# Reordered attention and feed-forward stages, and ternary weights made in the first stage

### Which function is being tuned?

```python
x = _layernorm(x + _L0_attn_ref(x, wq, wk, wv, wo))      # 16 heads, 4 key/value heads, head size 128, rotary, decay mask, no softmax
x = _layernorm(x + _L0_xattn_ref(x, ctx_2048, ...))      # 8 heads over channels, softmax
x = _layernorm(x + _L0_ffn_ref(x, w_gate, w_up, w_down)) # below; hidden size 1024
...
def act_quant(x):
    scale = 127.0 / jnp.clip(jnp.max(jnp.abs(x), axis=-1, keepdims=True), EPS)
    return jnp.clip(jnp.round(x * scale), -128.0, 127.0) / scale
def weight_quant(w):
    scale = jnp.clip(jnp.mean(jnp.abs(w)), EPS)
    return jnp.clip(jnp.round(w / scale), -1.0, 1.0) * scale
def h_bitlinear(x, w):
    return jnp.einsum('bsh,oh->bso', act_quant(fwht(x)), weight_quant(w))
gate = h_bitlinear(x, w_gate)
up = h_bitlinear(x, w_up)
return h_bitlinear(jax.nn.silu(gate) * up, w_down)
```

### What was edited?

The attention turn is reordered: the heads of group 0 come ahead of the value projections, the three shared banks are freed by two semaphores (rotated heads, value tiles) in place of one, the second half of a group's attend moves behind the next group's first scores, and the last turn is written out apart from the loop. The loads are ordered anew and the block that made the constants is merged into the stage. The three feed-forward weights are loaded in this stage, summed by VectorE at the end of turns 0 to 2, and rounded and made -1, 0 or 1 by ScalarE in the last turn, in 24 pieces of 512 columns. The feed-forward is rewritten with every slot written out: the first butterfly level is VectorE's, the rounding of x and the write of the norm are ScalarE's, the copy of x by GpSimd is gone, gp, up and hp are each one tile of 1024 columns instead of two of 512, and h and its transposes have two buffers.

```diff
+HEAD_STEPS = (((0,), (1, 2), (3, 4)),) + (((0, 1, 2), (3,), (4,)),) * 2 + (((), (), ()),)
...
+        head_use = lambda g, j: 5 * g + j + (ST_TILES if g else 0)
+        v_use = lambda t: 5 + t
+
...
             for n, part in enumerate((
-                    ((xT[:, :, 0:ST_TOK], aps["xT"][:, :, 0:ST_TOK]), (wv[:], aps["wvT"])),
-                    ((wk[:], aps["wkT"]), wq_part(0), (cosT[:], aps["rope0"][0]), (sinT[:], aps["rope0"][1])),
-                    (wq_part(1), (decay[:], aps["decay"])),
-                    (wq_part(2), (wo[:], aps["woT"])),
-                    (wq_part(3), (xT[:, :, ST_TOK:], aps["xT"][:, :, ST_TOK:]), (X[:], aps["x"])))):
+                    ((xT[:, :, 0:ST_TOK], aps["xT"][:, :, 0:ST_TOK]), (wk[:], aps["wkT"])),
+                    (wq_part(0),),
+                    ((cosT[:], aps["rope0"][0]), (sinT[:], aps["rope0"][1])),
+                    ((wv[:], aps["wvT"]), wq_part(1)),
+                    ((decay[:], aps["decay"]), wq_part(2), (wo[:], aps["woT"]), wq_part(3)),
+                    ((xT[:, :, ST_TOK:2 * ST_TOK], aps["xT"][:, :, ST_TOK:2 * ST_TOK]), (X[:], aps["x"]),
+                     (xT[:, :, 2 * ST_TOK:], aps["xT"][:, :, 2 * ST_TOK:])))):
                 for dst, src in part:
                     sp.dma_start(dst, src).then_inc(parts[n], 16)
             cross.start(sp)
+            ternary.operands.start(sp)
...
 
-                    pe.wait_ge(proj_free, i * PROJS + (n + 1))
+                    if n < 5 + 3:
+                        pe.wait_ge(rope_free, i * ROPES + (n + 1))
+                    elif n < 5 + ST_TILES + 3:
+                        pe.wait_ge(v_free, i * ST_TILES + (n - 7))
+                    else:
+                        pe.wait_ge(rope_free, i * ROPES + (n - ST_TILES + 1))
                     return proj[n % 3]
...
+                pe.wait_ge(xT_loaded, i + 1)
+                project_heads(0, range(5))
+                if last:
+                    pe.wait_ge(acc_free, i * 2 + 2)
+                    ternary.total(pe, accp[0][:, 0:3])
+                wait_part(pe, 3)
                 pe.wait_ge(xv_ready, i + 1)
                 for t in range(ST_TILES):
-                    ps = use_proj(t)
+                    ps = use_proj(v_use(t))
                     for kt in range(KT):
                         ins = nc.tensor.matmul(ps[:, :], xv[:, kt, t * P:(t + 1) * P], wv[:, kt, :],
                                                start=(kt == 0), stop=(kt == KT - 1))
                     ins.then_inc(proj_full, 1)
-                project_heads(0, range(5))
                 for g in range(HKV):
-                    if g + 1 < HKV:
-                        project_heads(g + 1, (0, 1))
-                        scores(g, 0)
-                        project_heads(g + 1, (2, 3))
-                        scores(g, 1)
-                        project_heads(g + 1, (4,))
+                    before, between, behind = HEAD_STEPS[g]
+                    project_heads(g + 1, before)
+                    if g + 1 == HKV:
+                        project_out(g - 1, 0)
+                    scores(g, 0)
+                    if g > 0:
+                        attend(g - 1, 1)
+                    project_heads(g + 1, between)
                     if g == 1:
                         pe.wait_ge(acc_free, i * 2 + 2)
-                    if g >= 1:
+                        if last:
+                            pe.wait_ge(ternary.scaled, 1)
+                    if 0 < g < HKV - 1:
                         project_out(g - 1, 0)
+                    if g > 0:
                         project_out(g - 1, 1)
-                    if g + 1 == HKV:
-                        scores(g, 0)
+                    scores(g, 1)
+                    attend(g, 0)
+                    project_heads(g + 1, behind)
+                    if g > 0:
                         project_out(g - 1, 2)
-                        scores(g, 1)
-                    attend(g, 0)
-                    if 1 <= g < HKV - 1:
-                        project_out(g - 1, 2)
-                    if g >= 1:
                         project_out(g - 1, 3)
-                    attend(g, 1)
+                attend(HKV - 1, 1)
                 for t in range(ST_TILES):
                     project_out(HKV - 1, t)
+
+            with pe.Fori(0, STS - 1) as i:
+                turn(i)
+            turn(STS - 1, last=True)
...
+                def make_ternary(p):
+
+                    for q in range(p, p + 4):
+                        ternary.round_piece(act, q)
+                        if q:
+                            ternary.sign_piece(act, q - 1)
+                    if p + 4 == 3 * W_PARTS:
+                        ternary.sign_piece(act, p + 3)
+
+                rotate_heads(0, range(5))
                 for t in range(ST_TILES):
-                    act.wait_ge(proj_full, i * PROJS + (t + 1))
+                    act.wait_ge(proj_full, i * PROJS + (v_use(t) + 1))
                     if t == 0:
                         act.wait_ge(pv_done, i * HALVES + 2)
-                    nc.scalar.copy(V[:, t, :], proj[t % 3][:, :]).then_inc(proj_free, 1)
-                rotate_group(0)
+                    nc.scalar.copy(V[:, t, :], proj[v_use(t) % 3][:, :]).then_inc(v_free, 1)
                 for g in range(HKV):
-                    if g + 1 < HKV:
-                        rotate_group(g + 1)
+                    before, between, behind = HEAD_STEPS[g]
+                    rotate_heads(g + 1, before)
+                    rotate_heads(g + 1, between)
+                    if g > 0:
+                        keep_output(g - 1, 1)
+                    rotate_heads(g + 1, behind)
                     keep_output(g, 0)
-                    keep_output(g, 1)
+                    if last and g > 0:
+                        make_ternary(4 * (g - 1))
+                keep_output(HKV - 1, 1)
+
...
+                if last:
+                    ternary.sum_parts(dve)
                 rope_heads(0, range(5))
-                wait_part(dve, 2)
+                wait_part(dve, 4)
+                if last:
+                    ternary.scales(dve, accp[0][:, 0:3])
                 for g in range(HKV):
-                    if g + 1 < HKV:
-                        rope_heads(g + 1, (0, 1))
+                    before, between, behind = HEAD_STEPS[g]
+                    rope_heads(g + 1, before)
                     mask(g, 0)
-                    if g + 1 < HKV:
-                        rope_heads(g + 1, (2, 3))
+                    rope_heads(g + 1, between)
                     mask(g, 1)
-                    if g + 1 < HKV:
-                        rope_heads(g + 1, (4,))
+                    rope_heads(g + 1, behind)
+                    if g == HKV - 1 and not last:
+                        ternary.operands.wait(dve)
+                        for c in range(W_PARTS):
+                            ternary.abs_part(i, c)
 
                 nxt = (i + 1) % STS
-                wait_part(dve, 4)
+                wait_part(dve, 5)
+                dve.sem_inc(xT_loaded, 1)
                 nc.vector.tensor_copy(xv[:, :, :], xT[:, :, ds(nxt * ST_TOK, ST_TOK)]).then_inc(xv_ready, 1)
...
-            ffn.wait(dve)
             for j in range(TURN_UNITS):
                 slot(TURNS - 1, j, link, more=(j < TURN_UNITS - 1))
-                if j < W_PARTS * 3 // 2:
-                    for n in (2 * j, 2 * j + 1):
-                        abs_part(nc, ffn, n // W_PARTS, n % W_PARTS)
...
+    def round_piece(self, act, p):
+
+        n, c = p // W_PARTS, p % W_PARTS * (KT * FH // W_PARTS)
+        piece = self.raw[:, n, c:c + KT * FH // W_PARTS]
+        act.wait_ge(self.scaled, 2)
+        self.nc.scalar.activation(piece, piece, ACT.Identity, bias=self.rounds[:, 0:1], scale=self.winv[:, n:n + 1]).then_inc(self.rounded, 1)
+
+    def sign_piece(self, act, p):
+
+        n, c = p // W_PARTS, p % W_PARTS * (KT * FH // W_PARTS)
+        act.wait_ge(self.rounded, p + 1)
+        self.nc.scalar.activation(self.tern[n][:, c:c + KT * FH // W_PARTS], self.raw[:, n, c:c + KT * FH // W_PARTS], ACT.Sign,
+                                  bias=self.rounds[:, 1:2], scale=1.0).then_inc(self.ready, 1)
+
...
-        def ternary(which, link):
-            for n in which:
-                ins = nc.vector.tensor_scalar(raw[n][:, :], raw[n][:, :], winv[:, n:n + 1], ROUND, ALU.mult, ALU.add)
-            link(ins)
-            for n in which:
-                ins = nc.vector.tensor_scalar(raw[n][:, :], raw[n][:, :], ROUND, 1.0, ALU.subtract, ALU.min)
-            link(ins)
-            for n in which:
-                nc.vector.tensor_scalar(tern[n][:, :], raw[n][:, :], -1.0, None, ALU.max).then_inc(weights_ready, 1)
+        def butterfly(eng, dst, src, run, sign):
...
+            for t in range(TILES + LAST_LAG):
+                transpose_h(t - 3)
+                transpose_hq(t - 4)
+                rotate_h(t - 3)
+                transpose_xq(t - 1)
```

(174 more changed lines are left out.)

403 lines of the change are left out of this document (213 added, 190 removed).

### What did one profiled run look like?

The page is one execution under the profiler, slowest core; times in us unless marked ns, Lnnn a source line. Parts: engine busy times, 40 slices in busy tenths (PEclk is TensorE's granted clock), DMA queues, the critical chain, the costliest instruction groups (busy, mean ns, idle before and its releaser), DMA issues. The chain is left out here.

```text
span 1346.9 us, 21512 instructions
## 1 busy us (share of the span) xinstructions
PE 1114.7 (83%) x6866; PEld 657.0 (49%) x6866; DVE 911.2 (68%) x1841; ACT 661.9 (49%) x1319; POOL 545.4 (40%) x512
## 2 busy tenths in 40 slices
PE   6999999999969999999985476775688886079986
PEld 2564563664634454445542255554255555035555
DVE  3436426335237999999996678896477775889661
ACT  3424415334327887887872156564144333345432
POOL 2313304314134545555531577774344554122120
PEclk9999999999968999999997799998799997589999
DMA  8000000000020000000001100000000000000000
GB/s 333 1 1 0 0 0 0 0 0 0 0 113 6 9 8 4 8 8 4 8 1 64 70 1 0 0 1 1 0 1 1 2 1 16 16 16 24 24 16 16
DMA packets 10613, 26.06 MB, mean 19 GB/s; under 512 B 1856, under 2 KB 5056, under 8 KB 9792
## 3 DMA queue, kind: packets, MB, share of 16 engines
q1 hardware_dynamic: 9984, 21.97, 4.5%
q10 hardware_dynamic: 576, 3.41, 0.6%
HBM read 23.28 MB, written 2.10 MB: 19 GB/s over the span
## 5 line engine op out<-in xcount | busy, mean ns | idle before, releaser
L824 DVE TENSOR_REDUCE b_nmax<-b_sp 128x2 f32<-128x512 f32 x256 | 168.8, 682 | 28.9 <-PE b_sp L593 28.0
L733 ACT ACTIVATE b_pt<-b_tp 128x512 f32<-128x512 f32 x256 | 139.1, 596 | 33.1 <-PE b_tp L605 32.7
L445 DVE TENSOR_TENSOR a_t<-a_proj,a_cosT 128x512 f32<-128x512 f32 x80 | 55.1, 688 | 114.7 <-ACT a_rot L381 114.4
L288 PE MATMUL a_proj<-a_xT,a_wq 128*128 x256 | 118.9, 602 | 0.0
L330 PE MATMUL a_accp<-a_wo,a_og 128*128 128x256 f32 x512 | 118.2, 384 | 0.0
L790 POOL TENSOR_TENSOR b_lo_part<-b_hi,b_xlo_rows 128x512 f32<-128x512 bf16 x64 | 67.2, 1050 | 108.9 <-ACT b_hi L718 108.9
L330 PEld LDWEIGHTS a_accp<-a_wo,a_og 128*128 128x128 f32 x512 | 95.3, 190 | 23.6 <-issue 12.0
L421 POOL TENSOR_TENSOR a_qr<-a_t 128x512 f32<-128x512 f32 x64 | 81.1, 1267 | 61.9 <-DVE a_t L446 61.9
L593 PE MATMUL b_sp<-b_qks 32*128 32x256 bf16 x512 | 85.4, 279 | 8.6 <-DVE b_nmax L824 7.4
L380 ACT COPY a_rot<-a_proj 64x512 f32<-64x512 f32 x80 | 46.6, 582 | 83.7 <-PE a_proj L288 81.5
L797 POOL TENSOR_TENSOR b_qks<-b_lo_part,b_xf 128x512 bf16<-128x512 f32 x64 | 81.9, 1280 | 13.3 <-POOL b_lo_part L790 10.5
(11 more groups left out here) (246 smaller groups left out, 2496.1 us busy)
## 6 DMA issues: line engine op xcount, KB each, us to landing
a_wq<-in_wqT SPq DMA_DIRECT2D x4, 512.0 KB, 8.7
a_wo<-in_woT SPq DMA_DIRECT2D x1, 2048.0 KB, 13.7
X<-in_x SPq DMA_DIRECT2D x1, 2048.0 KB, 21.8
b_cs<-in_ctx SPq DMA_DIRECT2D x16, 128.0 KB, 2.2
a_xT<-in_xT SPq DMA_DIRECT2D x1, 1536.0 KB, 17.6
e_v<-in_ctxT SPq DMA_DIRECT2D x6, 256.0 KB, 2.8
out<-X SPq DMA_DIRECT2D x3, 512.0 KB, 2.9
f_zq_in<-in_zq_in SPq DMA_DIRECT2D x1, 1408.0 KB, 7.1
```

The lines of the kernel that those rows point to most:

```text
L288: ins = nc.tensor.matmul(ps[:, :], w[:, kt, e0:e0 + DH], xT[:, kt, ds(i * ST_TOK, ST_TOK)], start=(kt == 0), stop=(kt == KT - 1))
L733: nc.scalar.activation(pt[:, j % 2, hh, :, :].rearrange("p k n -> p (k n)"), tp[hh % 2][:, :], ACT.Exp, scale=float(DC) ** -0.5).then_inc( ...
L824: nc.vector.tensor_reduce(nmax[:, j % 2, n, :], sp_[n % 2][:, :].rearrange("p (q n) -> p q n", q=QT), AX.X, ALU.max, negate=True).then_inc ...
```

### How fast was the old version?

| | us |
|---|---|
| time, median of 3 runs (lowest to highest) | 1341.67 (1339.04 to 1348.74) |
| the profiled execution: its time, its span | 1348.42, 1346.9 |
| first matmul of the kernel starts at | 10.15 |
| stretch 113 to 197 (about one attention turn): TensorE, VectorE, ScalarE, GpSimd busy | 80.87, 38.35, 32.18, 25.35 |
| stretch 365 to 700 (cross-attention), 335 us: TensorE, VectorE, ScalarE, GpSimd busy | 309.80, 288.87, 246.88, 163.33 |
| stretch 700 to 760 (into the feed-forward), 60 us: the same | 29.48, 40.83, 17.57, 13.58 |
| stretch 840 to 900 (steady feed-forward), 60 us: the same | 42.52, 53.73, 37.02, 47.40 |
| the products c_h<-c_act_g,c_up, two for each of 16 tiles, start from, to | 751.3, 918.7 |
| third weight made ternary, three operations from, to | 752.48, 758.08 |

### What was expected?

Each stage was taken as bound differently: attention by TensorE, cross-attention's last turn by VectorE, feed-forward by VectorE waiting out GpSimd's butterflies. Gains 3 + 7 + 10 + 26 = 46 us, from 1341.67 to 1296 us, range 1268 to 1318.

### What happened to the run time?

The kernel now needs 4.6% less time.

The changed kernel took 1281.59 us (median of 4 runs, 1276.69 to 1282.7), against 1342.34 us (median of 4, 1339.04 to 1348.74) for the kernel before on the same chip. The ratio is 0.9535, 95% interval 0.9491 to 0.9578: 4.65% faster.

A forecast was written before the change was run, and what follows sets the result against it.

The forecast's parts named there:

- Feed-forward pitch: Steady feed-forward, sixteen products: norm write and rounding to ScalarE, a third of butterflies to VectorE; 11.2 to 9.5 us a tile, 26 us.
- Attention: Decayed attention, TensorE busy 80.9 of 84 us a turn: only its waits can go, net 3 us gained.
- shorter start: Head of decayed attention: the 10.15 us wait ahead of TensorE's first matmul shrinks, 2 us gained.
- looser order: Decayed attention: TensorE's waits of 6.3 + 6.2 us for kept outputs and rotated heads shrink, 5 us gained.
- heads that open a turn: Decayed attention: next turn's heads need VectorE's rotation while it finishes the norm; with 24 ternary pieces, 4 us lost.
- 24 ternary pieces: Last attention turn: pieces sit between ScalarE's rotations; part of the 4 us taken back.
- Cross-attention's twelve sums: Cross-attention's last turn, bound by VectorE: it loses twelve sums of absolute values, 1.27 us a pair, 7 us gained.
- Handover to the feed-forward: Between cross-attention and feed-forward: VectorE's ternary work on three weights goes, 12 us, less 2 us; 10 us gained.
- one more slot: End of the feed-forward: one added slot costs 2 us, set against the handover's 12 us.
- The other side: Attention stalls TensorE 36 us, feed-forward stays at 11 us a tile through ScalarE: about 1361 us; slower by over 1%, chance 0.03.

### Why was the prediction right, and where its reasons were not?

The forecast was 1296 us, a gain of 46 us; measured were 1281.6 us, a gain of 61 us by the medians. The direction held and the time lay in the range, but the largest term was reached by a wrong step, and that its size came near is luck. The main cause of the gain is the feed-forward's pitch (the time from one tile to the next), 36 us of 72 in the traces. There the largest part that one run shows is a chain of small VectorE operations which the other engines had to wait for, about 20 us; the weights' work made elsewhere gave about 14 us and attention's order, by its waits, 12.5 us.

**Feed-forward pitch.** The step was: VectorE bounds the tile because its norm write and its rounding of x wait for GpSimd's butterflies; both move to ScalarE, so 11.2 us a tile become 9.5. The size was near (8.74 us; the products' stretch fell from 167.4 to 131.1 us), the reason was wrong. With just these two operations moved, the kernel before took 1347.7 us, no gain (ratio 1.001), although VectorE lost 14 of 72 us busy in 80. With the first butterfly level moved from GpSimd to VectorE it took 1359.6 us; there six of fifteen tiles took 12.7 to 12.9 us with TensorE's granted clock down (0.87 in the mean of such a tile), and the others about 11.0, so that neither engine's load set the pitch. What held it was a ring through one PSUM tile: rotation on TensorE, scale of the hidden row on VectorE, rounding, SiLU, second rounding and copy on ScalarE, next rotation. One lap in the trace of before took 11.34 us without a gap. The link that could be cut was the scale, 4.56 us in that lap: two maxima and six operations on one number per row, of which one comparison and two products took 0.59, 1.28 and 0.68 us. With that chain alone shortened to one maximum and four small operations (2.16 us in a traced tile), the old kernel took 1326.5 us, ratio 0.9854, about 20 us less; the products' stretch was 17.7 us shorter. With the long chain and the old order of ScalarE put back together into the changed kernel, it took 1304.1 us, ratio 0.9691 instead of 0.9535, about 21 us more. The prediction had the rows of these small operations in its busy sum ("four small operations go") and counted them as small; it should have asked who waited for the last of them, and ScalarE's 25.3 us of idle time ahead of eleven roundings of h answers that. With the short chain, TensorE's down product ahead of gate and up gave another 5 us of the products' stretch (3.6 us by the medians, with overlapping intervals); the third weight took 5.1 us of it, and 8.5 us stay without an experiment of their own.

The sum counted the third weight twice: 5.6 us in the handover, and again in the 11.2 us a tile, since its work lies within the products' stretch. Without it the pitch of before was about 10.8 us. Set against that, the pitch gave 31 us where 26 were forecast.

Why the small operations were long: `tensor_tensor` on 128x1 with both operands in SBUF took 1.11 and 1.19 us while GpSimd's butterflies ran, `tensor_scalar` on the same numbers 0.21 us (both in the changed kernel, the first with the long chain put back). In the kernel before the same product took 1.28 us beside a butterfly of 1.27 us, and 0.16 us one tile later, where it started between two of them. The Trainium skill, "SBUF — State Buffer", section "SBUF: two separate sides", says that VectorE and GpSimd share a port pair which is an exclusive lock, taken by a VectorE instruction with two SBUF inputs against a GpSimd one that reads SBUF; the trace agrees, even for one element a row.

**Attention.** The step was 2 us from the shorter start, 5 us from the looser order, 4 us lost to heads that open a turn: net 3 us. Measured: 15.4 us in the traces. The start gave 2.6 us and the loss was 3.1 us, both close to the forecast. The mis-sized term is the order: all 12.5 us of waits for kept outputs and rotated heads went, not 5. No run takes the order back by itself; this is read from the waits in the two traces. The remaining 3.4 us are TensorE's busy time: 89.0 us in a turn instead of 89.6, and 85.6 us instead of 86.9 in the first; this was measured and not explained. The feared cost of 24 ternary pieces on ScalarE in the last turn was nothing: that turn took 90.0 us like its neighbours, and with the weights' work taken out again attention ended no earlier.

**Cross-attention's twelve sums.** Forecast 7 us; the stretch lost 6.6 us.

**Handover to the feed-forward.** Forecast 12 us for weights no longer made there, less 2 us for one more slot. Measured 7.1 us to the first product and 5.1 us for the third weight; the added slot cost nothing that shows, as the tail became 0.8 us shorter. With loading, sums and ternary work put back as before, the changed kernel took 1297.4 us, about 14 us more by the ratios.

**The other side.** TensorE was to stall 3 us a head group through three banks: the new stall was 3.1 us in the whole of attention. ScalarE was to become the link of every round trip with its added operations. It did get them, and the feed-forward's lap does run through it (copy of xT, two roundings and copy of hT after the SiLU), but it stood still 0.9 us a tile ahead of SiLU and the lap took 8.74 us, not 11.

### What carries over to other kernels?

Where two engines of a pipeline are both near full, look for the ring between them: follow one buffer through all its users and add up the durations until it is free again. If the ring is as long as the pitch, moving load off the busiest engine gives nothing: here 14 of 72 us less on VectorE changed the time by 0.1%, and 2 us cut from a link of the ring gave 1.5%.

An operation on one number per row is cheap only if nothing holds it up. Beside a busy GpSimd give VectorE, for such numbers, forms with one SBUF operand and a scalar (`tensor_scalar` with two operations in it, 0.21 us here) in place of `tensor_tensor`, above all where another engine waits for the last of the chain. This holds for 128x1; a `tensor_scalar` of 128x256 from SBUF to SBUF was held up beside the butterflies too, 1.26 us in the mean for the norm's write against 0.40 us at its shortest.

Set-up work for a late stage, such as summing and rounding weights, belongs on an engine with room in an early stage that another engine bounds; here 24 pieces on ScalarE cost nothing there. When a variant is slower, look at the granted clock of the stretch before the edit is blamed: most of what the butterfly level seemed to cost on VectorE was TensorE's clock.

### What did the runs show of the hardware that was not expected?

TensorE's clock after the idle time at the head of cross-attention came back at different times in the same stage. Windows of after and of the changed kernel with one level back on GpSimd, which does the same work there (busy us of PE, PEld, DVE, ACT, POOL, then the granted clock):

```profile
382.00:389.00 7.00, 5.76 (x41) 3.27 (x40) 6.59 (x15) 4.36 (x9) 5.25 (x5) 0.97 0.07 19
389.00:396.00 7.00, 6.61 (x69) 3.29 (x68) 5.84 (x11) 6.18 (x14) 3.43 (x4) 1.00 0.01 2
```

```profile
382.00:389.00 7.00, 6.28 (x29) 3.36 (x30) 5.41 (x11) 3.72 (x8) 3.48 (x4) 0.50 0.06 19
389.00:396.00 7.00, 7.00 (x42) 3.12 (x40) 3.67 (x8) 3.89 (x9) 4.47 (x5) 0.57 0.00 0
```

And one of the kernel before, whose TensorE began this stage at 387.50 us:

```profile
404.00:411.00 7.00, 7.00 (x36) 3.09 (x34) 3.23 (x7) 3.63 (x8) 3.75 (x4) 0.50 0.00 0
```

In the first two TensorE had stood still 9.42 us, and began again at 372.17 and 373.32 us. In the first it was at 2.4 GHz from about 382 us, in the second at 1.2 GHz until about 395 us though it was busy 6.28 and 7.00 us of these two windows, in the kernel before at 1.2 GHz until about 412 us. The first residual sum follows 57.1 us behind attention in the first and 60.7 us in the second; in the kernel before it was 61.9 us. So the 4.8 us which the traces of before and after show there are in the main no gain of the change. The Trainium skill, "TensorE: Matmul & The Clock Gate", section "Part 1: The HAM clock gate (the "warmup" mystery)", says that the array runs at 1.2 or 2.4 GHz and that the return varies from run to run; the traces agree on both, and the time from TensorE's restart to the return was about 10, 22 and 24 us in these three.

The clock also fell and rose again within single tiles of the steady feed-forward, in the kernel before with the first butterfly level on VectorE: four matmuls of the up product took 1.03 us in one tile and 1.91 us in the next, and the mean granted clock of the two tiles was 1.00 and 0.87. TensorE had been busy 7.94 of the 10.97 us of the first, with no wait over 0.8 us, and had waited 1.31 and 0.55 us just ahead of the products that ran slow.
